# Routing of a two-expert FFN rebuilt: top-8 instructions pick the experts, TensorE accumulates the ranks, VectorE computes the slots

## The chip, the cores and the metric

The kernel runs on one core of a Trainium2 chip, as one launch. The metric is the device time of one execution in microseconds (us). The engines are TensorE (PE in the profile, its weight loads PEld), VectorE (DVE), ScalarE (ACT), GpSimd (POOL) and SyncE (SP, which only issues DMAs here).

## The reference

```python
# x: (2, 128, 32, 32), per batch 1024 tokens of 128 channels
x = x + conv_ref(_ln_c(x), W, b)                   # a Sinkhorn-like attention, 2 normalisations
t = _to_tokens(x)
t = t + ffn_ref(_ln_t(t), Wg, bg, W1, b1, W2, b2)  # 8 experts, the best 2 per token
...
gate_logits = xf @ Wg + bg
top_w, top_i = jax.lax.top_k(gate_logits, 2)
top_w = jax.nn.softmax(top_w, axis=-1)
w_dense = jnp.sum(jax.nn.one_hot(top_i, E) * top_w[..., None], axis=1)
for e in range(E):                                 # H = 512
    h = jax.nn.gelu(xf @ W1[e] + b1[e], approximate=False)
    out = out + w_dense[:, e:e + 1] * (h @ W2[e] + b2[e])
```

conv_ref makes q, k and v (with biases) from the normalised x, logits of 1024 x 1024 per batch, a logsumexp by rows (u), one by columns with u added (vpot), and multiplies the plan exp(logits + u + vpot) by v.

## The kernel before, in words

Every engine has its own program, written out in order; semaphores tie them together, and nothing reorders them.

**Attention.** It goes batch by batch (b = 0, 1). The row stage of a batch has eight tiles of 128 rows: TensorE makes the logits (`row_logits`, L502, six products of 512 columns), VectorE copies them to `s_rows` and takes the minima (`row_guard`, L930), ScalarE takes exponentials and sums (`row_exps`, L745). TensorE writes to three PSUM buffers in turn, so the logits of a tile wait for the row_guard three tiles back. Then `row_logsumexp`, `spread_lse` and `copy_lse` bring the row results to all partitions. The column stage has eight tiles too: TensorE transposes (`col_logits`, L526), VectorE adds and takes minima (`col_logit`, L946), ScalarE takes exponentials (`col_exps`, L768), TensorE multiplies by v (`plan_v`, L544). In batch 0's column stage stands also the channel normalisation of batch 1's input (its halves are u = 2 and u = 3): `norm_mean`, `norm_var` on TensorE (L468, L472), `norm_square`, `norm_seed` on ScalarE, `centre`, `norm` on VectorE.

**Routing.** Batch 0 is routed inside the attention of batch 1, batch 1 inside the FFN. TensorE transposes x to tokens in `ps_a` (`route_tokens`, L560) and makes gate logits (`route_gate`, L568). VectorE takes mean and variance and a first guess of the reciprocal root (`route_stats`, `route_moments`, `route_seed`); GpSimd refines it (`route_rstd`, 14 dependent steps, sets `rstd_done`); ScalarE writes the normalised tokens (`route_norm`, L778; `xf_done` rises once per half of the tiles, tiles 4 to 7 first). VectorE picks two experts in 14 dependent steps (`route_pick`). TensorE makes ranks within a tile and counts (`route_rank`, L576 and L577, two products). VectorE gets expert totals and their number of 128-row tiles; GpSimd makes prefixes over tiles and the slot of every token and choice (`route_slots`, sets `slots_done`), then scatters token rows to HBM in 16 indirect DMAs per batch (L430): eight for tiles 4 to 7, eight for tiles 0 to 3 once the second `xf_done` (batch 1: `xf_copied`) is there. `route_map` gives each FFN tile its expert.

**FFN.** 23 tiles per batch (TB), 46 in all, in steps p. TensorE at step p: `hidden(p)` (L663), the transpose `tokens(p + 2)` (L586), `outputs(p - 1)` (L672). tokens needs the tile's load by SP (L305), which waits for all 16 scatters of the batch. ScalarE: `gelu` and a copy of the transposed tokens. VectorE: `add_bias(p - 2)` (L1161), then `first_weights(p + 2)` (L1089), a copy of the expert's first weights; what else stands in a step is in `within(p, place)`, place 0 ahead of first_weights and place 1 behind it. tokens(0) and tokens(1) stand in TensorE's program between plan_v of tiles 6 and 7 of batch 1.

**Return.** ScalarE stores the results of batch 0's tiles; when all are stored, GpSimd starts gathering them back (L443) and scattering the results of batch 1's tiles (L438), in one row of 39 indirect DMAs. Of batch 1, the load of tile 31 and later waits for the scatter eight tiles back. Then the last loads, `scale_first`, `combine`, `mix` and the stores.

## Time and profile before

| | |
|---|---|
| median of 3 runs | 236.38 us (236.15 to 237.61) |
| the profiled execution | 236.1 us, its span 234.2 us |
| busy: PE, PEld | 198.5 us (85%), 157.6 us (67%) |
| busy: DVE, ACT, POOL | 121.6 us (52%), 136.9 us (58%), 90.0 us (38%) |
| chain that ended last | PE 42%, POOL 19%, issue 13%, DMA 11%, DVE 9%, ACT 4% |
| mean granted TensorE clock | 0.948 of full speed |

All times inside the execution count from the start of the span. Busy shares are averages over stages; what ends a wait is read in the stage. "Issue" is time in which an engine waited for nothing that the profile shows.

### The profile page before, as it was taken

To read this page: it belongs to the slowest core of one execution; us is meant where nothing else is said; L and a number is where in the kernel's file an instruction comes from. 1 tells how busy PE (TensorE), PEld (TensorE's weight loads), DVE (VectorE), ACT (ScalarE), POOL (GpSimd) and SP (SyncE) were. 2 spreads that over 40 slices of the span, in tenths; PEclk is the share of its full clock that TensorE was granted. 3 is DMA by queue.
4 is the path that set the end of the run, shared out by engine and by line. 5 is a ranking of instruction groups with operands and counts; after the bars stand their busy time and mean duration, and the time that the engine had idled before them with its cause. 6 is when DMAs were issued, how large, how long until landed. Compare 5 with 4: busy or idle time off the path is not lost.

```text
span 234.2 us, 4380 instructions
## 1 busy us (share of the span) xinstructions
PE 198.5 (85%) x1252; PEld 157.6 (67%) x1252; DVE 121.6 (52%) x347; ACT 136.9 (58%) x371; POOL 90.0 (38%) x192
## 2 busy tenths in 40 slices
PE   3897996999999956997399999999499899999423
PEld 0375874555568753563179999998499799998201
DVE  0276886587578987675037675333133223331535
ACT  2366696785624967546024886666276566666532
POOL 8100000000003127777103137777007777777730
PEclk9999999999999997999769999999999999999855
DMA  5999980000000000111221222322411232321193
GB/s 123 352 206 206 356 308 3 3 0 0 3 0 0 0 3 13 45 56 56 78 56 36 69 70 79 105 89 84 109 42 45 79 93 81 93 84 55 55 282 110
DMA packets 25702, 20.65 MB, mean 88 GB/s; under 512 B 4064, under 2 KB 21728, under 8 KB 25680
## 3 DMA queue, kind: packets, MB, share of 16 engines
q1 hardware_dynamic: 19520, 14.13, 22.3%
q0 software_dynamic: 2272, 4.67, 6.2%
q10 hardware_dynamic: 3888, 1.58, 2.5%
q8 instruction: 11, 0.18, 0.3%
q14 instruction: 11, 0.09, 0.1%
HBM read 11.18 MB, written 9.20 MB: 87 GB/s over the span
## 4 chain that ended last, share of the span: by engine, by line
PE 42%; POOL 19%; issue 13%; DMA 11%; DVE 9%; ACT 4%; SPq 1%; DVEq 0%; POOLq 0%; ACTq 0%
POOL xs_scratch L430 13%; PE ps_s L663 9%; PE ps_s L672 8%; PE ps_o L544 6%; PE ps_s L502 5%; DMA xs_sb<-xs_scratch 2%; DMA conv_wt_sb<-conv_wt 2%; DMA lse_bc<-ys_scratch 2%; DVE s_rows L930 2%; DMA xs_scratch<-seeds,slot_of 2%; PE ps_a L472 2%; DMA ys_scratch<-xn,xs_sb 2%; PE ps_o L502 2%; POOL ys_scratch L438 2%; PE ps_s L526 1%
## 5 line engine op out<-in xcount | busy, mean ns | idle before, releaser
L834 ACT ACTIVATE plan<-ps_s,w_now 128x128 f32<-128x128 f32 x184 | 52.6, 369 | 34.5 <-PE ps_s L663 34.5
L672 PE MATMUL ps_s<-w_sb,plan 128*128 x368 | 49.5, 278 | 0.4 <-ACT plan L834 0.4
L663 PE MATMUL ps_s<-xt_sb,w_now 128*128 128x128 f32 x368 | 49.7, 279 | 0.0
L663 PEld LDWEIGHTS ps_s<-xt_sb,w_now 128*128 128x128 f32 x368 | 45.7, 195 | 1.1 <-issue 1.0
L672 PEld LDWEIGHTS ps_s<-w_sb,plan 128*128 128x128 f32 x368 | 44.7, 192 | 1.1 <-issue 0.6
L1161 DVE TENSOR_TENSOR xn<-ps_s,b_sb 128x128 f32<-128x128 f32 x46 | 13.4, 292 | 57.1 <-PE ps_s L672 55.4
L430 POOL DMA_INDIRECT xs_scratch<-seeds,slot_of x32 | 31.5, 984 | 10.3 <-issue 9.1
L544 PE MATMUL ps_o<-plan,vs_sb 128*128 128x512 f32 x64 | 33.1, 643 | 1.9 <-ACT plan L768 1.1
L373 POOL TENSOR_TENSOR rsq<-rsq 128x8 f32<-128x8 f32 x6 | 1.3, 210 | 80.8 <-DVE rsq L999 80.5
L745 ACT ACTIVATE plan<-s_rows,row_min 128x1024 f32<-128x1024 f32 x16 | 18.5, 1153 | 14.0 <-DVE s_rows L930 13.0
L438 POOL DMA_INDIRECT ys_scratch<-xn,xs_sb x23 | 22.3, 972 | 7.0 <-issue 7.0
L768 ACT ACTIVATE plan<-negz,col_min 128x1024 f32<-128x1024 f32 x16 | 18.3, 1145 | 10.2 <-PE ps_o L544 7.7
L946 DVE CUSTOM_DVE_ANT_0 negz<-ps_s,lse_bc 128x1024 f32<-128x1024 f32 x16 | 19.4, 1222 | 8.7 <-PE ps_s L526 6.3
L443 POOL DMA_INDIRECT negz<-ys_scratch,slot_of x16 | 15.8, 986 | 16.3 <-DMA ys_scratch<-xn 11.8
L526 PEld LDWEIGHTS ps_s<-ident,s_rows 128*128 128x128 f32 x128 | 15.2, 145 | 10.1 <-issue 5.3
L544 PEld LDWEIGHTS ps_o<-plan,vs_sb 128*128 128x128 f32 x64 | 11.8, 205 | 13.1 <-issue 10.9
L1089 DVE COPY w_now<-w_sb 128x516 f32 x46 | 19.9, 434 | 1.1 <-issue 1.1
L526 PE MATMUL ps_s<-ident,s_rows 128*128 128x128 f32 x128 | 17.1, 282 | 3.7 <-DVE col_min L946 3.7
L586 PE MATMUL ps_o<-ident,xs_sb 128*128 128x128 f32 x44 | 12.2, 278 | 4.5 <-DMA xs_sb<-xs_scratch 4.3
L930 DVE TENSOR_SCALAR_CACHE_REDUCE s_rows<-ps_s 128x1024 f32<-128x1024 f32 x12 | 14.7, 1223 | 1.7 <-PE ps_s L502 0.6
L827 ACT ACTIVATE xt_sb<-ps_o 128x128 f32<-128x128 f32 x44 | 13.0, 295 | 2.7 <-PE ps_o L586 2.7
L586 PEld LDWEIGHTS ps_o<-ident,xs_sb 128*128 128x128 f32 x44 | 6.4, 145 | 5.2 <-DMA xs_sb<-xs_scratch 5.2
(152 smaller groups left out, 248.9 us busy)
## 6 DMA issues: line engine op xcount, KB each, us to landing
w_sb<-w SPq DMA_DIRECT2D x2, 2048.0 KB, 16.1
xs_sb<-xs_scratch SPq DMA_DIRECT2D x23, 64.5 KB, 1.8
xs_scratch<-zeros SPq DMA_DIRECT2D x1, 1472.0 KB, 9.6
xs_sb<-xs_scratch SPq DMA_DIRECT2D x23, 64.0 KB, 1.9
ys_scratch<-xn ACTq DMA_DIRECT2D x23, 64.0 KB
x_sb<-x SPq DMA_DIRECT2D x4, 256.0 KB, 5.2
lse_bc<-ys_scratch SPq DMA_DIRECT2D x4, 256.0 KB, 4.2
xs_scratch<-negz SPq DMA_DIRECT2D x1, 774.0 KB, 14.6
```

Source lines behind the costliest of these rows:

```text
L430: pool.indirect_dma_start(to, bass.IndirectOffsetOnAxis(slot_of[:, b, k, i:i + 1], 0), row, None)\
L438: pool.indirect_dma_start(ys1_dram, bass.IndirectOffsetOnAxis(xs_sb[:, g % ROWS, C:C + 1].bitcast(I32), 0), ys1_sb[:, g % RING, :], None). ...
L526: mm = pe.transpose(ps_s[:, i % 2, k // (NT // 2), tile(k % (NT // 2))], s_rows[:, k, tile(i)], ident[:, :])
L544: mm = pe.matmul(ps_o[:, h, :], vs_sb[:, j % 2, :], plan[:, j % 2, cols(h)], start=(i == 0), stop=(i == NT - 1))
L586: pe.transpose(token_bank(g), xs_sb[:, g % ROWS, 0:C], ident[:, :]).then_inc(xs_tr, 1)
L663: mm = pe.matmul(ps_h[:, g % 2, tile(k)], w1_now[:, g % RING, tile(k)], xt_sb[:, g % 2, :], start=True, stop=True)
L672: mm = pe.matmul(ps_y[:, g % 2, :], act_g[:, g % 4, tile(k)], w2_sb[:, bass.ds(expert[g], 1), k, :].rearrange("p o c -> p (o c)"), start=( ...
L745: act.activation(plan[:, j % 2, :], s_rows[:, j % NT, :], ACT.Exp, bias=row_min[:, j:j + 1], scale=-1.0, accum_out=row_sum[:, j:j + 1])\
L834: ins = act.activation(act_g[:, g % 4, tile(k)], ps_h[:, g % 2, tile(k)], ACT.Gelu, bias=w1_now[:, g % RING, H + k:H + k + 1])
L930: dve.tensor_scalar(s_rows[:, j % NT, :], row_buf(j % NT).rearrange("p h n -> p (h n)"), 0.0, BIG, ALU.add, ALU.min, accum_out=row_min[:, ...
L946: dve.tensor_tensor_reduce(out=negz[:, j % 2, :], in0=ps_s[:, j % 2].rearrange("p h n -> p (h n)"), in1=lse_bc[:, j // NT, :], scale=1.0, ...
L1089: dve.tensor_copy(w1_now[:, g % RING, :], w1_sb[:, bass.ds(expert[g], 1), :].rearrange("p o h -> p (o h)"))\
```

## The change

The routing is rewritten and moved:

- `route_pick`: per batch, VectorE runs eight `max` (the 8 greatest of a token's 8 logits, sorted) and eight `max_index` instead of the reductions and comparisons.
- `route_rank`: ten float32r products instead of two, which accumulate ranks with the prefixes over tiles, and the totals, in `rank_bank`, a part of `ps_a`'s second bank.
- `route_slots` is on VectorE (seven dependent steps), the prefixes on GpSimd are gone. `route_map` takes two more steps over.
- `route_rstd` of batch 1 is on VectorE (ten dependent steps); that of batch 0 stays on GpSimd.
- Places: in batch 1's row stage pick stands behind tile 3 and slots behind tile 4; TensorE's ranks stand ahead of the logits of the last tile; ScalarE's first four route_norm stand behind tile 2 instead of 4. In the FFN pick moves from steps 4 to 6 to step 2, route_norm from 4 to 7 to 2 to 5, ranks from step 7 to the end of step 4, slots to step 5, route_map from 8 to 6.
- Attention: `norm_var(2)` and `norm_var(3)` each move up by a place in batch 0's column stage; in batch 1, five products without use (`keep_warm`) stand behind spread_lse.

```diff
 def route_rank(b):                                    # TensorE
     pe.wait_ge(sel_done, b + 1)
     pe.wait_ge(xf_done, 2 * b + 1)
-    chosen = gl[:, CHOSEN, :, :].rearrange("p t e -> p (t e)")
-    pe.matmul(ps_a[:, 1, 0:NT * E], before[:, :], chosen, start=True, stop=True)
-    pe.matmul(ps_a[:, 1, NT * E:2 * NT * E], ones[:, :], chosen, start=True, stop=True).then_inc(rank_mm, 1)
+    pe.matmul(rank_bank[:, E:], ones_r[:, :], chosen[:, :], start=True, stop=False)
+    pe.matmul(rank_bank[:, 0:E], before_r[:, :], chosen[:, 0:E], start=False, stop=False)
+    pe.matmul(rank_bank[:, E:NT * E], before_r[:, :], chosen[:, E:], start=False, stop=False)
+    for t in range(2, NT + 1):
+        mm = pe.matmul(rank_bank[:, t * E:], ones_r[:, :], chosen[:, 0:(NT + 1 - t) * E], start=False, stop=(t == NT))
+    mm.then_inc(rank_mm, 1)
...
     for i in range(NT):                               # TensorE, row stage
+        if b >= 1 and i == NT - 1:
+            route_rank(b - 1)
         row_logits(b, i)
...
-    if b >= 1:
-        route_rank(b - 1)
...
+        norm_var(2 * b + 2)
+    else:
+        keep_warm(5, ps_a[:, 1, 2 * P:3 * P])
...
-            if i < 2:
-                norm_var(u + i)
+            if i == 0:
+                norm_var(u + 1)
...
-    if p == 7:
-        route_rank(B - 1)
     if 1 <= p <= G:
         outputs(p - 1)
+    if p == 4:
+        route_rank(B - 1)
...
-                    if b >= 1 and i == 4:              # ScalarE
+                    if b >= 1 and i == 2:
                         for k in range(NT // 2, NT):
                             route_norm(b - 1, k)
...
-    if 4 <= p < 8:
+    if 2 <= p < 6:
         for i in range(2):
-            route_norm(B - 1, (2 * (p - 4) + i + NT // 2) % NT)
+            route_norm(B - 1, (2 * (p - 2) + i + NT // 2) % NT)
...
+    def route_rstd():                                 # VectorE, batch 1
+        var, y, z = (rsq[:, k, :] for k in range(3))
+        for _ in range(3):
+            chained(dve.scalar_tensor_tensor, z, y, -0.5, y, ALU.mult, ALU.mult)
+            chained(dve.tensor_tensor, z, z, var, ALU.mult)
+            chained(dve.scalar_tensor_tensor, y, z, 1.5, y, ALU.add, ALU.mult)
+        after_last()
+        dve.scalar_tensor_tensor(rsq[:, 3, :], moments[:, :, 0], -1.0, y, ALU.mult, ALU.mult).then_inc(rstd_done, 1)
...
+    def route_pick(b, part):
         if part == 0:
...
+        elif part == 1:
+            after_last()
+            for i in range(NT):
+                ins = dve.max(top8[:, i, :], gl[:, LOG, i, :])
...
+        elif part == 2:
+            after_last()
+            for i in range(NT):
+                ins = dve.max_index(top8_at[:, i, :], top8[:, i, :], gl[:, LOG, i, :])
...
+    def route_slots(b):
+        tiles, ends, base = (tiles_e[:, k, :] for k in range(3))
+        in_expert, total = rank_bank[:, 0:NT * E].rearrange("p (t e) -> p t e", e=E), rank_bank[:, NT * E:]
+        dve.wait_ge(rank_mm, b + 1)
...
-                    if i in PICK_TILES:
...
+                    if i == 3:
+                        for part in range(4):
+                            route_pick(b - 1, part)
+                    if i == 4:
+                        route_slots(b - 1)
...
             route_seed(b)
+            route_rstd()
             route_gate(b)
-        elif p in (4, 5, 6):
...
+        elif (p, place) == (2, 0):
+            route_pick(b, 0)
+            route_pick(b, 1)
+        elif (p, place) == (2, 1):
+            route_pick(b, 2)
+            route_pick(b, 3)
+        elif (p, place) == (4, 1):
             copy_normed(b, 0)
-        elif (p, place) == (7, 1):
-            for part in range(4):
-                route_rank(b, part)
+        elif (p, place) == (5, 0):
+            route_slots(b)
...
```

VectorE's program in batch 1's row stage, behind the reduction of tile 3 (L930, `s_rows`), stands before the change like this (`gl` and `gs` are the routing's logits and small columns; each row is an instruction, and "xN" N of them):

```order
L930 TENSOR_SCALAR s_rows,row_min<-ps_s 128x1024 x2
L971 TENSOR_TENSOR gl<-gl,rsq 128x64
L971 TENSOR_TENSOR gl<-gl,gate_b_sb 128x64
L971 TENSOR_REDUCE gs<-gl 128x8
L971 TENSOR_TENSOR gl<-gl,gs 128x64
L930 TENSOR_SCALAR s_rows,row_min<-ps_o 128x1024
L971 TENSOR_TENSOR gl<-gl,e_rank 128x64
L971 TENSOR_REDUCE gs<-gl 128x8
L971 TENSOR_TENSOR gl<-gl,gs 128x64
L971 SCALAR_TENSOR_TENSOR gl<-gl 128x64
L971 TENSOR_REDUCE gs<-gl 128x8
L930 TENSOR_SCALAR s_rows,row_min<-ps_s 128x1024
```

The steps of the pick lie between the reductions of tiles 4 to 7, four or five at a time. At the same place in the changed program (L914 is now the reduction):

```order
L955 TENSOR_TENSOR gl<-gl,gate_b_sb 128x64
L1016 MAX top<-gl 128x8 x8
L1022 MAX_INDEX top_at<-top,gl 128x8 x8
L955 TENSOR_TENSOR gl<-e_nos,top_at 128x128
L1031 TENSOR_TENSOR chosen<-gl 128x64
L1033 TENSOR_TENSOR gs<-top 128x8
L914 TENSOR_SCALAR s_rows,row_min<-ps_s 128x1024
L955 TENSOR_TENSOR cmp<-ps_a,tile_starts 128x64
L955 TENSOR_REDUCE tiles_e<-cmp 128x8
L955 TENSOR_TENSOR cmp<-e_below,tiles_e 128x64
```

The whole pick now stands ahead of the reduction of tile 4, and the slots, of which three steps are shown, between it and the reduction of tile 5.

TensorE's program in batch 0's column stage, from the second mean product (L468) on, before (L472 is norm_var):

```order
L468 MATMUL ps_a<-x_sb,mean_w 128x512
L526 MATMUL ps_s<-ident,s_rows 128x128 x8
L544 MATMUL ps_o<-plan,vs_sb 128x512 x2
L472 MATMUL ps_a<-sq,mean_w 128x512
L526 MATMUL ps_s<-ident,s_rows 128x128 x8
```

and in the changed program (L446 the mean, L450 norm_var, L504 the transposes, L522 plan_v):

```order
L446 MATMUL ps_a<-x_sb,mean_w 128x512
L450 MATMUL ps_a<-sq,mean_w 128x512
L504 MATMUL ps_s<-ident,s_rows 128x128 x8
L522 MATMUL ps_o<-plan,vs_sb 128x512 x2
L450 MATMUL ps_a<-sq,mean_w 128x512
```

The first variance product moved ahead of the transposes of tile 2, and the second to the place where the first had been.

VectorE's program in the FFN, from the end of step 1 (L1007 copies the gate logits, L1161 is add_bias, L1089 first_weights), before:

```order
L999 TENSOR_SCALAR rsq<-rsq 128x8
L1007 COPY gl<-ps_o 128x64
L263 TENSOR_LOAD tile_map
L1161 ISA
L1161 TENSOR_TENSOR xn<-ps_s,b_sb 128x128
L1089 ISA
L1089 COPY w_now<-w_sb 128x516
```

and in the changed program (L1004, L1150 and L1080 are the same three):

```order
L955 SCALAR_TENSOR_TENSOR rsq<-rsq 128x8
L997 SCALAR_TENSOR_TENSOR rsq<-moments,rsq 128x8
L1004 COPY gl<-ps_o 128x64
L269 TENSOR_LOAD tile_map
L1150 ISA
L1150 TENSOR_TENSOR xn<-ps_s,b_sb 128x128
L955 TENSOR_TENSOR gl<-gl,rsq 128x64
L955 TENSOR_TENSOR gl<-gl,gate_b_sb 128x64
L1016 MAX top<-gl 128x8 x8
L1080 ISA
L1080 COPY w_now<-w_sb 128x516
L1022 MAX_INDEX top_at<-top,gl 128x8 x8
```

The ten steps of route_rstd (the last two are shown) came in ahead of the gate copy, and the first half of the pick between add_bias and first_weights of step 2.

## Rows read from the trace of the kernel before

**Rows 1.** Chain that ended last, in order of time: start us, us, what.

```profile
109.56 0.96 POOL xs_scratch L430
110.83 2.41 DMA xs_scratch<-seeds,slot_of
```

**Rows 2.** Timeline of TensorE: start us, us, what, [idle before <- what ended it].

```profile
90.33 1.86 PE L526 MATMUL ps_s<-ident,s_rows 128*128 128x128 f32 x8 [2.26 <-DVE col_min L946]
...
108.16 1.96 PE L544 MATMUL ps_o<-plan,vs_sb 128*128 128x512 f32 x4 [0.22 <-DVE vs_sb L957]
115.08 0.47 PE L586 MATMUL ps_s<-ident,xs_sb 128*128 128x128 f32 x1 [4.96 <-DMA xs_sb<-xs_scratch]
...
116.10 3.62 PE L544 MATMUL ps_o<-plan,vs_sb 128*128 128x512 f32 x4
...
162.62 1.06 PE L663 MATMUL ps_s<-xt_sb,w_now 128*128 128x128 f32 x8
166.99 0.33 PE L586 MATMUL ps_o<-ident,xs_sb 128*128 128x128 f32 x1 [3.31 <-DMA xs_sb<-xs_scratch]
```

**Rows 3.** Timeline of GpSimd: refining, first scatters of each batch, gathers.

```profile
77.09 0.25 POOL L381 TENSOR_SCALAR rsq<-rsq 128x8 f32<-128x8 f32 x1
...
91.61 1.20 POOL L430 DMA_INDIRECT xs_scratch<-seeds,slot_of  x1 [0.62 <-POOL slot_of L403]
...
143.57 1.08 POOL L430 DMA_INDIRECT xs_scratch<-seeds,slot_of  x1 [0.54 <-POOL slot_of L403]
...
175.62 0.99 POOL L443 DMA_INDIRECT negz<-ys_scratch,slot_of  x1 [11.78 <-DMA ys_scratch<-xn]
...
224.36 0.95 POOL L443 DMA_INDIRECT negz<-ys_scratch,slot_of  x1 [0.31 <-issue]
```

**Rows 4.** Timeline of VectorE, row stage of batch 1 and step 1 of the FFN.

```profile
72.04 0.64 DVE L989 BATCH_NORM_AGGREGATE moments<-stats 128x2 f32<-128x6 f32 x8
72.72 0.17 DVE L971 TENSOR_SCALAR rsq<-moments 128x8 f32<-128x8 f32 x1
...
76.54 1.23 DVE L930 TENSOR_SCALAR_CACHE_REDUCE s_rows<-ps_s 128x1024 f32<-128x1024 f32 x1
...
79.05 0.22 DVE L971 TENSOR_TENSOR gl<-gl,rsq 128x64 f32<-128x64 f32 x1
79.31 0.22 DVE L971 TENSOR_TENSOR gl<-gl,gate_b_sb 128x64 f32<-128x64 f32 x1
...
84.65 1.22 DVE L930 TENSOR_SCALAR_CACHE_REDUCE s_rows<-ps_s 128x1024 f32<-128x1024 f32 x1
...
125.99 0.23 DVE L1007 COPY gl<-ps_o 128x64 f32<-128x64 f32 x1 [0.26 <-PE ps_o L568]
```

**Rows 5.** Timeline of TensorE: the last row tile, the gate products, step 4.

```profile
80.42 0.62 PE L502 MATMUL ps_s<-qk_hi 128*128 128x512 f32 x2
...
124.10 1.85 PE L568 MATMUL ps_o<-gate_wc,x_sb 128*128 128x8 f32 x16
...
129.68 1.06 PE L663 MATMUL ps_s<-xt_sb,w_now 128*128 128x128 f32 x8
```

**Rows 6.** Timeline of ScalarE: the normalised tokens of batch 0.

```profile
80.32 1.49 ACT L778 ACTIVATE seeds<-ps_a,rsq 128x128 f32<-128x128 f32 x4
...
98.82 0.44 ACT L778 ACTIVATE seeds<-ps_a,rsq 128x128 f32<-128x128 f32 x1
```

**Rows 7.** Timeline of TensorE, column stage of batch 0.

```profile
39.13 1.09 PE L526 MATMUL ps_s<-ident,s_rows 128*128 128x128 f32 x8 [1.47 <-DVE col_min L946]
...
43.11 1.02 PE L472 MATMUL ps_a<-sq,mean_w 128*128 128x512 f32 x2
```

**Rows 8.** Windows: stretch, its length, busy time by engine, then PEclk (granted clock).

```profile
90.50:93.50 3.00, 3.00 (x10) 2.12 (x10) 2.58 (x7) 2.88 (x6) 2.00 (x4) 0.50 0.06 20
114.50:121.00 6.50, 5.64 (x13) 3.28 (x14) 1.24 (x3) 0.56 (x2) 0.00 (x0) 0.50 0.35 95
166.00:168.00 2.00, 1.01 (x8) 0.95 (x9) 0.00 (x0) 0.28 (x1) 0.00 (x0) 1.00 0.52 127
```

167 lines of the change are left out of this document (64 added, 103 removed).

## The prediction

> **What bounds the kernel now.** I read the chain of waits first, since the shares of busy time (PE 85%) mix stages with different limits. From about 91 to 111 us the chain is GpSimd, issuing sixteen scatters of batch 0's tokens one every 1.27 us; behind the last come its landing (2.41 us) and the first loads [rows 1]. TensorE's timeline shows who waits: its program has the first two token transposes ahead of the last plan_v, so after plan_v of tile 6 it stands idle for 4.96 us, and plan_v of tile 7 then runs in 3.62 us where tile 6 took 1.96 [rows 2]. The windows say why: from 114.5 to 121 us the granted clock is 0.50, the lower of its two levels, 1.2 GHz [rows 8]. The same happens once more: the transpose of tile 23, the first of batch 1, comes 3.31 us late at 166.99, because batch 1's scatters started only at 143.57 [rows 2, 3]. From 175.62 on GpSimd is the row that everything else follows: 39 gathers and scatters back to back, the last issued at 224.36 [rows 3]. The first of them waits 11.78 us for batch 0's last stored result. So whatever brings the results of batch 0's 23 tiles forward brings the end forward by as much, and nothing in the change touches that row itself.
>
> The two waits for scatters are thus the prize, 4.96 and 3.31 us, with the slow clock behind the first on top. The question is what else ends them, and what the moved work costs where it now stands.
>
> **The change part by part.** All times are of the profiled execution, 236.1 us with its surroundings, 234.2 of span; it lies 0.3 under the median of 236.38, which I neglect.
>
> *Variance products, batch 0's column stage.* norm_var(2) stands behind plan_v of tile 0 and costs TensorE some 1.0 us there at 43.11, between products that follow each other without a gap. It moves ahead of the transposes of tile 2, in front of which TensorE idles 1.47 us [rows 7]; what hides it is that wait for VectorE. ScalarE gets its variances earlier by the same amount. Bounds: nothing, if another wait fills the gap, and 1.1. I take **-0.9**, near the whole product, as TensorE is the busy side there.
>
> *The pick in the row stage.* The reduction of tile 3 starts at 76.54, lasts 1.23 and so ends at 77.8; GpSimd has the refined root ready at 77.34, so VectorE need not wait for it [rows 3, 4]. Two chained steps cost 0.26 each (start to start of the two at 79.05 and 79.31). No row shows max or max_index. The nearest are the eight bn_aggr, 0.64 us together, 0.08 each, which too are independent, small and of a few elements; the other end is a chained step, 0.26. I take 0.08, because only the first of each eight waits. Sixteen make 1.3, with 0.5 before and 0.6 behind them (two chained steps and a short one) the pick is 2.4 us and ends at 80.2. The reduction of tile 4 follows to 81.4 [rows 4].
>
> The Trainium skill speaks against this price, in VectorE: DVE Perf Modes: its section on two Vector instructions with no wait between them counts the index search as two, a load of values and the search, and its section on where the cycles go (for N=2048 bf16) gives an instruction about 150 cycles of fixed cost. By that 24 instructions would cost, as an estimate, 0.16 us each at 0.96 GHz or some 4 us with their elements, 2.7 more per batch, and the sum below would be 235.3. The bn_aggr row, 0.08 each, disagrees with the fixed cost; no row here shows the search, so the rule stays as a rival.
>
> *Ranks and slots.* TensorE reaches the ranks when the logits of tile 6 end, where the last tile's now start, 80.42. Ten small products at the rate of the gate's sixteen (1.85 us, 0.12 each) take 1.2, so 81.6 [rows 5]. ScalarE's four route_norm, 1.49 us, which must have emptied the bank, start behind row_exps of tile 2 and are done before that [rows 6]. VectorE then has seven chained steps, 1.9 us: slots at 83.5. Before they were there at 91.0, 0.62 ahead of the first scatter [rows 3]. That is 7.5 us earlier, but it is not the gain, for two reasons.
>
> First, the second eight scatters need tiles 0 to 3 normalised. These four route_norm have not moved: they stand one by one behind col_exps of tiles 0 to 3, the last ending at 98.82 + 0.44 = 99.3 [rows 6]. The first eight scatters go from 84.1 to 94.3 (8 x 1.27), then GpSimd waits. The ninth started before at 110.83 - 7 x 1.27 = 101.9 [rows 1]. So the wait changes its owner from GpSimd to ScalarE's place in the column stage, and at most 101.9 - 99.4 = 2.5 us come out.
>
> Second, the reductions of tiles 5 to 7 now queue behind pick and slots on VectorE: three of 1.22 us from 83.5 end at 87.2, where the last ended before at 84.65 + 1.22 = 85.9 [rows 4]. The column stage, and with it those route_norm, slips 1.2 us or so. keep_warm is to fill the gap in which TensorE's clock fell at 90.5; 3.0 us there are at 0.50 [rows 8], so it can give back up to 1.5. But the reductions' delay makes TensorE idle about 3 us ahead of the column transposes, in the same stage, and a fall there costs the same. I take nothing, bounds 0 and -1.5.
>
> Ninth scatter at 99.4 + 1.2 = 100.6, so scatters, loads and first transposes are 101.9 - 100.6 = **1.4** earlier (rounded up), bounds 0 and 2.5.
>
> *The clock behind the wait.* plan_v of tile 6 ends at 110.0 + 1.2 = 111.2, the transposes come at 115.08 - 1.4 = 113.7: idle 2.5 instead of 4.96 us. The idle of 3.31 at 166.99 left the clock at 1.00, that of 4.96 did not [rows 2, 8]. If it stays up, plan_v of tile 7 saves 3.62 - 1.96 = 1.7; the first hidden products at half rate ran beside the residual additions and give little more. I take **-2.0**, bounds 0 and -2.8 (half of the 5.64 busy at half rate).
>
> *First steps of the FFN.* route_rstd's ten chained steps on VectorE, 0.17 each with some 0.04 between, add 2.0 us behind step 1, so the gate copy that began at 125.99 [rows 4] ends at 128.0. Queued behind it are add_bias(0), and then, ahead of first_weights of tile 4, half of the pick (0.5 + 0.64). The weights are there at 130.0; hidden(4) started at 129.68 [rows 5], so TensorE waits 0.35. The second half of the pick, 1.3, delays add_bias(1) to 131.75, for which outputs(3) waits, some 0.7 more. Ten rank products take 1.2 where two took 0.5: 0.6. Together **+1.6**; bounds 0.6 (only the products) and 2.5.
>
> *Batch 1's scatters.* Ranks after step 4 at about 133.9, slots 1.9 later, first scatter at 136.4 instead of 143.57: 7.2 earlier [rows 3]. Their second half needs copies that VectorE makes in step 6, 9 us after the first. So tile 23 could be transposed at 159.8; TensorE wants it behind hidden(21), 162.62 + 0.9 = 163.5, later by the 1.6 above. The wait is gone and the next thing that is late is nothing but TensorE's own row: 166.99 - 163.5 = **-3.5**, bounds -3.5 and, if something holds the scatters, 0.
>
> The rest (float32r copies of two constants on GpSimd at the start, two more steps in route_map beside waits of VectorE, route_norm two steps earlier on ScalarE, which waits for TensorE in every step) I cost at nothing: cover is there of more than a microsecond each time.
>
> Sum: 236.1 - 0.9 - 1.4 - 2.0 + 1.6 - 3.5 = **229.9 us**.
>
> **The rivals.**
>
> *The clock falls in spite of the shorter wait.* For it: the idle of 2.26 us ahead of 90.33 was followed by 0.50, so 2.5 can be enough [rows 2, 8]. Against it: the 3.31 that did nothing. Then the 2.0 stay: 231.9. The Trainium skill, TensorE: Matmul & The Clock Gate, Part 1, has the same two levels and makes the gate follow how busy the array has recently been; the trace agrees, with 0.50 after two idles and 1.00 after a third.
>
> *keep_warm wins.* The clock holds through the row and column stage too, all 1.5 come back: 228.4. Against it the longer idle ahead of the column transposes.
>
> *The small instructions are dear, and it gets slower.* Place: VectorE behind the reduction of tile 3, where the reductions of tiles 4 to 7 queue, and step 2 of the FFN, where add_bias and first_weights queue. If the search for the index takes two instructions, there are 24, and at a chained step's 0.26 they cost 6.2 instead of 1.3: 4.9 per batch, 9.8 in all, 239.7. It decides from 6.2 us in all, which is 0.28 each for 16 or 0.18 for 24. Against it: the bn_aggr at 0.08 [rows 4].
>
> *They are half dear.* At 0.17, what a short step of 8 elements lasts [rows 4], 24 cost 4.1: 2.8 per batch more, at the same two places, 235.5. Against it again the bn_aggr. It is where the rule of VectorE: DVE Perf Modes in the Trainium skill would lead.
>
> *The second wait stays.* The scatters of batch 1 start earlier, but their second half or the loads behind them are held: 229.9 + 3.5 = 233.4. It is the case in which half of the change doesn't do what it says.
>
> **How the numbers follow.** The forecast 0.42, the clock falls 0.22, keep_warm wins 0.10, second wait stays 0.10, half dear 0.08, dear and slower 0.08. The likeliest is the forecast, **229.9 us**. From 228.0 (keep_warm, and a little less in the FFN) to 234.5 (the second wait, with the variance product gaining nothing) only the two dear cases are left out, with the tails of the others: the range. About 1% is what a measurement of this kernel tells from no change, so faster means under 234.0: the first four cases but for a part of the fourth, 0.79; within 1%: that part and half dear, 0.13; slower 0.08.
>
> **What would show it.** Right: sixteen max and max_index lasting some 0.08 each; slots near 83 and a gap of some microseconds between the eighth and ninth scatter of batch 0; the last row reduction a microsecond later against the start of the stage; idle ahead of the first transposes of 2 to 3 us with a granted clock of 1.00 behind it; waits of TensorE for w1_now and y_done in steps 4 and 5; no idle ahead of tile 23; the row of 39 on GpSimd unchanged at some 50 us. Wrong: a first transpose as late as before (ScalarE's route_norm even later), 0.50 behind the wait, or reductions and first_weights that queue for more than 2 us behind the pick.

## The result, and the profile of the changed kernel

The changed kernel took 231.29 us (median of 4 executions, 228.66 to 233.8) against 237.0 for the kernel before on the same chip; the ratio is 0.967, 95% interval 0.959 to 0.975. Executions that are longer at a lower granted clock, here 233.8 and 233.05, count in the medians of this document and not in its ratios. The profiled execution is that of 228.66 us, with a span of 226.7, 7.5 less than before.

These milestones, all starts in us from the beginning of the span, split the 7.5 us. The fourth column is a second profile of the changed kernel, used further down.

| start of | before | after | after, again | interval before / after / again |
|---|---|---|---|---|
| batch 0's first row product | 22.15 | 20.77 | 22.49 | 22.15 / 20.77 / 22.49 |
| batch 1's first row reduction | 69.18 | 66.60 | 68.39 | 47.03 / 45.83 / 45.90 |
| transpose of tile 0 | 115.08 | 110.51 | 112.39 | 45.90 / 43.91 / 44.00 |
| hidden(1) | 122.20 | 115.62 | 117.30 | 7.12 / 5.11 / 4.91 |
| hidden(8) | 137.78 | 133.49 | 135.14 | 15.58 / 17.87 / 17.84 |
| hidden(22) | 168.18 | 160.26 | 161.97 | 30.40 / 26.77 / 26.83 |
| first gather | 175.62 | 167.69 | 170.71 | 7.44 / 7.43 / 8.74 |
| end of span | 234.2 | 226.7 | 229.8 | 58.6 / 59.0 / 59.1 |

The five intervals from the second to the sixth row are what the change touches: -1.20, -1.99, -2.01, +2.29 and -3.63 give -6.5 us, the second profile gives as much, and the prediction had -6.2. The first row is not the change's: see the repeats.

VectorE's timeline of batch 1's row stage answers to [rows 4]:

```profile
75.35 0.22 DVE L955 TENSOR_TENSOR gl<-gl,gate_b_sb 128x64 f32<-128x64 f32 x1
75.61 0.65 DVE L1016 MAX8 top<-gl 128x8 f32<-128x8 f32 x8
76.29 0.09 DVE L1022 MATCH_VALUE_LOAD top_at<-top,gl 128x8 f32 x1
76.36 0.16 DVE L1022 FIND_INDEX8 top_at<-top,gl 128x8 uint32<-128x8 f32 x1
76.44 0.07 DVE L1022 MATCH_VALUE_LOAD top_at<-top,gl 128x8 f32 x1
...
77.51 0.29 DVE L955 TENSOR_TENSOR gl<-e_nos,top_at 128x128 f32<-128x128 f32 x1
...
81.05 0.29 DVE L1049 TENSOR_REDUCE slot_of<-gl 128x16 int32<-128x128 f32 x1
...
83.53 1.22 DVE L914 TENSOR_SCALAR_CACHE_REDUCE s_rows<-ps_s 128x1024 f32<-128x1024 f32 x1
```

The eight MAX8 take 0.65 us together, 0.08 each: one lasts 0.15, but the next starts 0.07 behind it. Each max_index is two instructions, a load of values and the search, which last 0.07 and 0.16, and a pair starts every 0.15 us (76.29 to 76.44): 1.2 for eight. The pick lasts from 75.09 to 78.06, and the last reduction starts 16.93 us behind the stage's first, where it was 15.47 before.

GpSimd's timeline, to be held against [rows 3]:

```profile
82.20 1.19 POOL L408 DMA_INDIRECT xs_scratch<-seeds,slot_of  x1 [7.48 <-DVE slot_of L1049]
...
91.29 0.96 POOL L408 DMA_INDIRECT xs_scratch<-seeds,slot_of  x1 [0.31 <-issue]
97.62 0.96 POOL L408 DMA_INDIRECT xs_scratch<-seeds,slot_of  x1 [5.37 <-ACT seeds L762]
...
130.03 1.00 POOL L408 DMA_INDIRECT xs_scratch<-seeds,slot_of  x1 [20.75 <-DVE slot_of L1049]
...
167.69 0.98 POOL L421 DMA_INDIRECT negz<-ys_scratch,slot_of  x1 [17.53 <-DMA ys_scratch<-xn]
...
216.94 0.94 POOL L421 DMA_INDIRECT negz<-ys_scratch,slot_of  x1 [0.30 <-issue]
```

Batch 0's scatters begin 9.4 us earlier, but the ninth only 4.35 (2.6 of either is the earlier start of the whole row stage): GpSimd stands idle for 5.37 us until ScalarE has normalised tile 3 (96.90 + 0.44). Batch 1's begin 13.5 us earlier, 7.0 of it against hidden(1). The row of 39 gathers and scatters is what it was, 49.25 us from the first to the last (48.74 before).

TensorE's timeline answers to [rows 2]:

```profile
106.32 1.95 PE L522 MATMUL ps_o<-plan,vs_sb 128*128 128x512 f32 x4 [0.29 <-DVE vs_sb L941]
110.51 0.33 PE L567 MATMUL ps_s<-ident,xs_sb 128*128 128x128 f32 x1 [2.23 <-DMA xs_sb<-xs_scratch]
...
111.42 1.89 PE L522 MATMUL ps_o<-plan,vs_sb 128*128 128x512 f32 x4
...
125.65 1.15 PE L656 MATMUL ps_s<-w_sb,plan 128*128 x8 [1.19 <-DVE xn L1150]
126.56 0.28 PE L553 MATMUL ps_a<-chosen,ones_r 128*128 128x64 f32 x1
...
126.89 0.92 PE L557 MATMUL ps_a<-chosen,ones_r 128*128 128x56 f32 x7
127.67 1.14 PE L647 MATMUL ps_s<-xt_sb,w_now 128*128 128x128 f32 x8
...
160.26 1.06 PE L647 MATMUL ps_s<-xt_sb,w_now 128*128 128x128 f32 x8
161.16 0.27 PE L567 MATMUL ps_o<-ident,xs_sb 128*128 128x128 f32 x1
```

The wait ahead of the first transposes is 2.23 us instead of 4.96, and plan_v of tile 7 behind it runs at full rate, 1.89 instead of 3.62. In step 4 outputs(3) waits 1.19 us for add_bias(1) on VectorE (it starts 1.46 us behind the transpose ahead of it, outputs(2) 0.11), and the ten rank products take 1.1. At 161.16 the transpose of tile 24 follows its predecessors with no gap; nothing waits at tile 23 either. The windows (length, busy time by engine, granted clock) show the clock in the two stretches in which [rows 8] had 0.50:

```profile
88.00:91.50 3.50, 1.64 (x11) 1.16 (x10) 3.30 (x7) 2.31 (x4) 2.58 (x4) 1.00 0.12 37
91.50:94.50 3.00, 3.00 (x14) 1.78 (x13) 2.67 (x10) 2.09 (x6) 0.75 (x1) 1.00 0.14 44
110.00:116.00 6.00, 4.80 (x27) 3.39 (x28) 1.80 (x4) 1.86 (x7) 0.00 (x0) 1.00 0.43 111
```

### The profile page after: what moved, and what is told of

Same layout as the page of the kernel before. It is cut to its first block, busy times and chain, and to the rows that moved or that the text cites. A ratio compares the mean times of both kernels' runs of the same rounds, so it can differ in the third digit from the quotient of the medians.

```text
span 226.7 us, 4436 instructions
## 1 busy us (share of the span) xinstructions
PE 196.6 (87%) x1274; PEld 157.2 (69%) x1274; DVE 124.4 (55%) x391; ACT 136.5 (60%) x371; POOL 79.3 (35%) x161
## 4 chain that ended last, share of the span: by engine, by line
PE 54%; DVE 12%; DMA 10%; issue 10%; POOL 6%; ACT 5%; SPq 1%; DVEq 0%; POOLq 0%; ACTq 0%
PE ps_s L656 14%; PE ps_s L647 14%; PE ps_o L522 7%; PE ps_s L480 5%; POOL xs_scratch L408 3%; PE ps_s L504 3%; DMA conv_wt_sb<-conv_wt 2%; DMA xs_sb<-xs_scratch 2%; DVE s_rows L914 2%; DMA lse_bc<-ys_scratch 2%; POOL ys_scratch L416 2%; DMA ys_scratch<-xn,xs_sb 2%; PE ps_o L480 2%; PE ps_o L567 2%; PE ps_a L462 2%
## 5 line engine op out<-in xcount | busy, mean ns | idle before, releaser
L647 PE MATMUL ps_s<-xt_sb,w_now 128*128 128x128 f32 x368 | 49.1, 276 | 0.0
L408 POOL DMA_INDIRECT xs_scratch<-seeds,slot_of x32 | 31.1, 973 | 42.4 <-DVE slot_of L1049 28.2
L647 PEld LDWEIGHTS ps_s<-xt_sb,w_now 128*128 128x128 f32 x368 | 44.8, 192 | 0.6 <-issue 0.5
L1150 DVE TENSOR_TENSOR xn<-ps_s,b_sb 128x128 f32<-128x128 f32 x46 | 13.4, 291 | 53.8 <-PE ps_s L656 51.4
L522 PE MATMUL ps_o<-plan,vs_sb 128*128 128x512 f32 x64 | 30.6, 600 | 2.4 <-ACT plan L752 1.8
L930 DVE CUSTOM_DVE_ANT_0 negz<-ps_s,lse_bc 128x1024 f32<-128x1024 f32 x16 | 19.4, 1221 | 7.5 <-PE ps_s L504 5.2
L376 POOL TENSOR_TENSOR rsq<-rsq 128x8 f32<-128x8 f32 x3 | 0.6, 199 | 63.6 <-DVE rsq L984 63.5
L504 PEld LDWEIGHTS ps_s<-ident,s_rows 128*128 128x128 f32 x128 | 14.6, 141 | 10.6 <-issue 5.3
L1080 DVE COPY w_now<-w_sb 128x516 f32 x46 | 20.0, 436 | 0.6 <-issue 0.6
L504 PE MATMUL ps_s<-ident,s_rows 128*128 128x128 f32 x128 | 16.6, 274 | 3.9 <-DVE s_rows L914 2.8
L522 PEld LDWEIGHTS ps_o<-plan,vs_sb 128*128 128x128 f32 x64 | 10.9, 190 | 12.4 <-issue 10.0
L914 DVE TENSOR_SCALAR_CACHE_REDUCE s_rows<-ps_s 128x1024 f32<-128x1024 f32 x12 | 14.6, 1223 | 1.5 <-PE ps_s L480 0.6
L446 PE MATMUL ps_a<-x_sb,mean_w 128*128 128x512 f32 x8 | 6.0, 841 | 3.9 <-DMA x_sb<-x 3.9
```

The source lines that it names most:

```text
L408: pool.indirect_dma_start(to, bass.IndirectOffsetOnAxis(slot_of[:, b, k, i:i + 1], 0), row, None)\
L504: mm = pe.transpose(ps_s[:, i % 2, k // (NT // 2), tile(k % (NT // 2))], s_rows[:, k, tile(i)], ident[:, :])
L522: mm = pe.matmul(ps_o[:, h, :], vs_sb[:, j % 2, :], plan[:, j % 2, cols(h)], start=(i == 0), stop=(i == NT - 1))
L647: mm = pe.matmul(ps_h[:, g % 2, tile(k)], w1_now[:, g % RING, tile(k)], xt_sb[:, g % 2, :], start=True, stop=True)
L914: dve.tensor_scalar(s_rows[:, j % NT, :], row_buf(j % NT).rearrange("p h n -> p (h n)"), 0.0, BIG, ALU.add, ALU.min, accum_out=row_min[:, ...
L930: dve.tensor_tensor_reduce(out=negz[:, j % 2, :], in0=ps_s[:, j % 2].rearrange("p h n -> p (h n)"), in1=lse_bc[:, j // NT, :], scale=1.0, ...
```

## The experiments

Each kernel ran against the kernel before on one chip; its ratio to that is given with its 95% interval. Within one kernel the time varies by some 1%, so stages are compared by intervals between milestones of the traces. Line numbers shift by a few from kernel to kernel.

### The changed kernel again, and the kernel before again

No edit.

> The changed kernel once more, with nothing edited. Theory (three pieces of the time belong to the execution and not to the program): batch 0's first row product at 21 to 23 us instead of 20.8, the stretch from batch 1's last row reduction's start to its first column reduction either 4.4 us or 5.4 to 5.7, the landing of the last stored FFN tile 2.4 to 4.1 us behind its issue; the median of undisturbed runs 229 to 231.5, so that the profile of the changed kernel that was read first lies at the low end. Rival (the changed kernel begins 1.4 us earlier by its program): 20.8 again, and runs near 228.7.

> The kernel before the change once more, nothing edited, for one profile. Theory (the start differs from execution to execution): batch 0's first row product anywhere from 20.8 to 23.1 us; the wait of 3.3 us at tile 23 and the 5.0 us ahead of the first transpose of sorted rows are there again, and the granted clock reads 0.50 behind the latter. Rival (each program has its own start): 22.1 to 22.2 us.

Measured: 231.1 us, ratio 0.970 (0.964 to 0.977), for the changed kernel; the profile of the one before took 239.91. The first row product came at 22.49 and 22.37 us, against 20.77 in the first profile of the changed kernel and 22.15 before; over all profiles below it is 21.7 to 23.1. The two variance products at the start show where it comes from, first in the first profile, then in the second (TensorE's timelines):

```profile
8.53 1.98 PE L450 MATMUL ps_a<-sq,mean_w 128*128 128x512 f32 x4 [0.66 <-ACT sq L700]
```

```profile
8.78 3.78 PE L450 MATMUL ps_a<-sq,mean_w 128*128 128x512 f32 x4
```

The same four matmuls at the same place take 1.98 or 3.78 us. So 1.4 us of the first profile's gain is the moment at which TensorE reached its full rate in that execution, not the change.

GpSimd's first gather, which waits for batch 0's last store, shows a second such piece: it starts 2.4 us behind the store's issue in the first profile (165.26 to 167.69), 3.7 in the second (166.98 to 170.71). The DMA queues in the 1.3 us from the issue on (queue and kind: packets, MB, share of 16 engines), first profile, then second:

```profile
q10 hardware_dynamic: 144, 0.07, 16.7%
```

```profile
q10 hardware_dynamic: 135, 0.06, 15.7%
q8 instruction: 1, 0.02, 4.7%
```

The store is the 144 packets on q10. In the second profile a packet of 16 KB on another queue, q8, starts 0.86 us behind the issue, and nine of the store's packets start only when it has ended, 1.8 us behind the issue, where the others had all started by 1.2.

In the kernel before, run again, the first transposes waited 4.86 us, with a granted clock of 0.52 from 114.5 to 121, and the wait at tile 23 came again at 3.33 us, but this time the clock fell behind it; here are TensorE's row and the window (same columns as above):

```profile
166.94 0.48 PE L586 MATMUL ps_o<-ident,xs_sb 128*128 128x128 f32 x1 [3.33 <-DMA xs_sb<-xs_scratch]
```

```profile
168.00:170.00 2.00, 2.00 (x11) 2.00 (x11) 0.58 (x2) 0.00 (x0) 0.00 (x0) 0.50 0.70 157
```

In [rows 8] the clock was 1.00 behind the same wait. So one profile does not tell whether the clock falls behind a wait of 3.3 us.

### The variance products put back

```diff
                     norm_mean(2 * b + 3)
-                    norm_var(2 * b + 2)
...
-                        if i == 0:
-                            norm_var(u + 1)
+                        if i < 2:
+                            norm_var(u + i)
```

> The changed kernel with batch 1's two variance products put back behind the first and second plan product of batch 0's column stage; all else as changed. Theory (those two products stood in the chain of that stage): the time from batch 0's first row product to batch 1's first row reduction goes from 45.8 us back to 47.0 (it was 47.03 before the change), and the whole time rises by 0.9 to 1.2 us. Rival (the 1.2 us came from TensorE's speed in that stretch, which differs from execution to execution, and not from the order): the stretch stays at 45.8 and the time within 0.3 us. What is also read here: batch 0's first row product, 20.8 us from the start in the changed kernel and 22.2 before, if the 1.4 us belongs to the program it is 20.8 again, if it differs from execution to execution it may be either.

Measured: 232.94 us, ratio 0.986 (0.977 to 0.994). The stretch from batch 0's first row product to batch 1's first reduction is 47.06 us, as before the change; in the eleven other profiles of the changed order it is 45.8 to 45.9. The order is worth 1.2 us there, and TensorE's rows tell of what it is made; the kernel before, then the changed one, then this one:

```profile
46.56 1.02 PE L472 MATMUL ps_a<-sq,mean_w 128*128 128x512 f32 x2
47.42 1.04 PE L526 MATMUL ps_s<-ident,s_rows 128*128 128x128 f32 x8
...
51.57 1.96 PE L544 MATMUL ps_o<-plan,vs_sb 128*128 128x512 f32 x4 [0.52 <-DVE vs_sb L957]
```

```profile
48.98 1.95 PE L522 MATMUL ps_o<-plan,vs_sb 128*128 128x512 f32 x4 [0.22 <-DVE vs_sb L941]
```

```profile
51.38 1.95 PE L522 MATMUL ps_o<-plan,vs_sb 128*128 128x512 f32 x4 [0.52 <-DVE vs_sb L940]
```

The second variance product's old place is empty in the changed kernel, 0.86 us (46.56 to 47.42), and the wait for VectorE's `vs_sb` two plan products later is 0.3 shorter. The whole time rose by more, about 1.6% against the second series of the changed kernel. In this profile 1.3 us of it stands at the border of batch 1's row and column stage (5.67 us from the last row reduction to the first column reduction, 4.39 in the changed kernel), where the granted clock was 0.60 and 0.55 (86 to 90 us). Three profiles below that keep the changed order show the same, 5.4 to 5.8 us, so the border does not tell of this edit; the mean clock was 0.954 to 0.962 in its four executions, 0.968 and 0.965 in the two profiles of the changed kernel, and where the rest of the rise comes from stays open.

### Without the five idle products

```diff
-                else:
-                    keep_warm(5, ps_a[:, 1, 2 * P:3 * P])
```

> The changed kernel without the five idle products behind batch 1's row stage. Theory (they kept TensorE at full clock at the head of that column stage): the granted clock reads 0.50 from about 90 to 93 us as it did before the change, the first plan products take 2.8 us and more instead of 1.96, and tile 6's plan product comes 0.7 us later against the first column reduction; the whole time rises by about 0.7 us, less what the wait for the scatters swallows, as the first transpose of sorted rows waits 2.2 us for data and the scatters do not depend on the products: 0 to 0.7. Rival (as the prediction had it, they give nothing): the column stage keeps its length.

Measured: 231.08 us, ratio 0.974 (0.966 to 0.982). The column stage, first to last reduction, is 17.14 us instead of 16.43, and the first plan products take 2.67 us instead of 1.96 (TensorE's timeline):

```profile
90.79 1.97 PE L504 MATMUL ps_s<-ident,s_rows 128*128 128x128 f32 x8 [2.17 <-DVE col_min L928]
92.69 2.67 PE L522 MATMUL ps_o<-plan,vs_sb 128*128 128x512 f32 x4
```

The window over them has the granted clock that [rows 8] had there, 0.50:

```profile
92.00:94.00 2.00, 2.00 (x6) 1.18 (x5) 1.72 (x5) 1.83 (x5) 1.52 (x2) 0.50 0.12 37
```

Five products buy 0.7 us in this stage; the whole times (0.974 against 0.970) cannot show it. The transpose of tile 0 came 44.6 us behind the first row reduction, 43.9 with them, so hardly any of it was swallowed. Here the clock also fell behind the wait of 2.19 us ahead of the first transposes (0.50 from 116 to 118 us), which the expectation did not have. It costs 1.1 to 1.3 us more of this profile (6.24 from the transpose of tile 0 to hidden(1), 4.91 and 5.11 in the changed kernel).

### The normalisations moved into the row stage

```diff
                         for k in range(NT // 2, NT):
                             route_norm(b - 1, k)
+                    if b >= 1 and i in (3, 4):
+                        for k in range(2 * (i - 3), 2 * (i - 2)):
+                            route_norm(b - 1, k)
...
-                    if b >= 1 and i < NT // 2:
-                        route_norm(b - 1, i)
```

> The changed kernel with ScalarE's normalisation of batch 0's tiles 0 to 3 moved from behind the column exponentials of tiles 0 to 3 to behind the row exponentials of tiles 3 and 4. Theory (the second eight scatters were held by these normalisations, the ninth stood 5.4 us idle and the first transpose of sorted rows 2.2 us): the ninth scatter follows the eighth with no idle time at about 91 us instead of 97.6, the transpose's wait of 2.2 us is gone, and the whole time falls by 1.9 to 2.2 us. Rival (another wait ends there as late, the column stage's own end or the loads of the sorted rows): the scatters move up, and the first transpose gains less than 0.5 us. Rival two: ScalarE becomes late in the row stage and gives back 0.5 us or more there.

Measured: 226.8 us, ratio 0.955 (0.945 to 0.964). GpSimd's eighth and ninth scatter, and TensorE's first transposes:

```profile
93.70 0.96 POOL L408 DMA_INDIRECT xs_scratch<-seeds,slot_of  x1 [0.31 <-issue]
94.97 0.96 POOL L408 DMA_INDIRECT xs_scratch<-seeds,slot_of  x1 [0.30 <-issue]
```

```profile
107.53 3.93 PE L522 MATMUL ps_o<-plan,vs_sb 128*128 128x512 f32 x8
111.30 0.38 PE L567 MATMUL ps_s<-ident,xs_sb 128*128 128x128 f32 x2
```

Both waits are gone, GpSimd's 5.37 and TensorE's 2.23, and the row stage is no longer than it was (16.94). From the last column reduction to the transpose of tile 0 it is 3.6 us instead of 6.2, and to hidden(1) 8.0 instead of 11.3. The profiled execution took 229.91 us, 3.1 above the median: its first row product came at 23.12, the border of the stages took 5.42, and the first gather started 3.7 us behind the last store. What held the transposes in the changed kernel was ScalarE's place for four small instructions, and it is worth 3 us.

### The normalisations one step later

```diff
-                    if b >= 1 and i < NT // 2:
-                        route_norm(b - 1, i)
+                    if b >= 1 and 1 <= i <= NT // 2:
+                        route_norm(b - 1, i - 1)
```

> The changed kernel with the normalisation of batch 0's tiles 0 to 3 one column step later, behind the column exponentials of tiles 1 to 4. Theory (the clock falls when TensorE waits as long as it did before the change, and stayed up only because the wait became 2.2 us): the ninth scatter comes 2.6 us later, the first transpose of sorted rows waits 4.8 us, the granted clock reads 0.50 behind that wait, the last plan product takes 3.6 us instead of 1.9, and hidden(1) starts 4.6 us later against the first column reduction (32.3 us behind it instead of 27.7): the time rises by 4.6. Rival (the length of that wait doesn't set the clock, or the idle products keep it up): 0.9 and more behind the wait, 30.3 us, the time rises by 2.6 alone.

Measured: 236.0 us, ratio 0.989 (0.983 to 0.996), some 2% above the changed kernel. hidden(1) starts 32.5 us behind the first column reduction. TensorE's timeline and the window:

```profile
114.71 1.06 PE L567 MATMUL ps_s<-ident,xs_sb 128*128 128x128 f32 x2 [5.24 <-DMA xs_sb<-xs_scratch]
115.56 3.62 PE L522 MATMUL ps_o<-plan,vs_sb 128*128 128x512 f32 x4
118.97 1.92 PE L647 MATMUL ps_s<-xt_sb,w_now 128*128 128x128 f32 x8
```

```profile
114.50:121.00 6.50, 6.18 (x16) 3.83 (x17) 1.62 (x3) 0.63 (x3) 0.00 (x0) 0.50 0.35 86
```

These are the lines of the kernel before, brought back by a wait alone: the ninth scatter comes 2.6 us later behind the first, and hidden(1) 4.8 later. The theory holds and the rival falls.

### Batch 1's routing at its former steps

```diff
-                elif (p, place) == (2, 0):
-                    route_pick(b, 0)
-                    route_pick(b, 1)
-                elif (p, place) == (2, 1):
-                    route_pick(b, 2)
-                    route_pick(b, 3)
+                elif p in (4, 5):
+                    route_pick(b, 2 * (p - 4) + place)
...
-                if p == 4:
+                if p == 6:
                     route_rank(B - 1)
```

The slots go to step 7, the copies and the map behind them to steps 6 and 8. The ranks stand at the end of step 6, a little ahead of where they were, and ScalarE's normalisations stay at steps 2 to 5.

> The changed kernel with batch 1's pick, rank products and slots put back to FFN steps 4 to 7, the pick in four parts over two steps. Theory (the rebuilt routing alone ends the wait at tile 23, and the early, bunched pick only costs there): outputs(3) no longer waits 1.2 us for VectorE, hidden(1) to hidden(8) falls from 17.9 us by about 1.2, the scatters of batch 1 begin near 134 us and end near 154, still ahead of tile 22, and the whole time falls by about 1.2 us. Rival (the pick costs the same wherever it stands, since VectorE is behind by its whole length): no change within 0.4. Rival two (the scatters now come too late): a wait of 1 us or more again near tile 23, and the time is the same or rises by up to 2.

Measured: 229.61 us, ratio 0.969 (0.959 to 0.978): no difference from the changed kernel that the times can show. In the trace hidden(1) to hidden(8) takes 16.18 us instead of 17.87, outputs(3) does not wait, and nothing waits at tile 23, though the scatters begin only at 133.77. In this execution the first gather started 4.1 us behind the issue of the last store, 1.6 more than in the first profile of the changed kernel, which gave most of the gain back; a packet on q8 stands in the store's way here too. So the wait at tile 23 goes with the rebuilt routing; moving the pick up was not needed for that and costs 1.7 us of TensorE's time. Against hidden(1) the scatters still begin 4.8 us earlier than before the change, and 3.66 of that is the way from the first rank product to the first scatter: 7.13 us before (136.44 to 143.57), 3.47 here (130.30 to 133.77).

### Both edits together

The edits of the two kernels above that moved the normalisations into the row stage and batch 1's routing back.

> The normalisation of batch 0's tiles 0 to 3 in the row stage and batch 1's pick, ranks and slots at FFN steps 4 to 7, together. Theory (two separate pieces of the chain): both gains add, hidden(1) 8.0 us behind the last column reduction (11.3 in the changed kernel), hidden(1) to hidden(8) 16.2 us (17.9): 3.3 and 1.7, and the time is 224 to 226 us with 0.8 to 1.3 us given back at tile 31 where the sorted rows of batch 1 wait for GpSimd. Rival (the second gain is swallowed by that wait at tile 31): 225.5 to 227, no better than the first edit alone.

Measured: 226.63 us, ratio 0.959 (0.953 to 0.965). In the trace both gains are there: 8.0 us from the last column reduction to hidden(1), 16.2 from there to hidden(8), a profiled time of 225.35, with a wait of 1.39 at tile 31. The median is no better than with the first edit alone, so whether the second adds to the time stays open.

### The slots behind the row stage

```diff
-                        if i == 4:
-                            route_slots(b - 1)
                 row_logsumexp(b, 0)
+                if b >= 1:
+                    route_slots(b - 1)
                 row_logsumexp(b, 1)
```

> The changed kernel with batch 0's seven slot instructions moved from behind VectorE's fifth row guard to behind the first row log-sum, where VectorE stands idle for 2.8 us. Theory (VectorE is the bound of batch 1's row stage, and each microsecond of routing put into it is paid in full): the time from the first to the last row reduction falls from 16.9 us by 1.8, the first scatter comes 3.8 us later, the scatters then run one behind the other and the first transpose of sorted rows comes 42.7 us behind the first row reduction (43.9 in the changed kernel) with a wait of 2.8 us ahead of it instead of 2.2; the time falls by about 1.3. Rival (the row stage is bound by TensorE or ScalarE just as well): its length stays within 0.4 us of 16.9, and the time rises. Rival two (the longer wait brings the clock down): the gain is lost behind the wait, no change or up to 1 us more.

Measured: 230.9 us, ratio 0.978 (0.970 to 0.986). The row stage falls from 16.93 to 14.93 us, so VectorE is its bound and the slots cost 2.0 there. The transpose of tile 0 comes 42.4 us behind the first row reduction, 1.5 earlier. Then the second rival takes it all; TensorE's timeline and two windows:

```profile
110.53 0.33 PE L567 MATMUL ps_s<-ident,xs_sb 128*128 128x128 f32 x1 [2.63 <-DMA xs_sb<-xs_scratch]
111.26 0.47 PE L567 MATMUL ps_s<-ident,xs_sb 128*128 128x128 f32 x1 [0.40 <-DMA xs_sb<-xs_scratch]
111.52 3.35 PE L522 MATMUL ps_o<-plan,vs_sb 128*128 128x512 f32 x4
114.71 1.05 PE L647 MATMUL ps_s<-xt_sb,w_now 128*128 128x128 f32 x8
```

```profile
110.00:111.00 1.00, 0.33 (x1) 0.14 (x1) 0.00 (x0) 0.10 (x1) 0.00 (x0) 1.00 0.46 128
...
112.00:113.00 1.00, 1.00 (x2) 0.34 (x1) 0.00 (x0) 0.04 (x1) 0.00 (x0) 0.50 0.46 132
```

The wait is 2.63 us instead of 2.23, the clock falls, and plan_v of tile 7 takes 3.35 us instead of 1.89: 1.5 us back.

### Two fewer gathers ahead of the last scatter

On the kernel with both edits:

```diff
-            GATHERED_EARLY = TOP * NT * (QUARTERS - 1) // QUARTERS
+            GATHERED_EARLY = TOP * NT * (QUARTERS - 1) // QUARTERS - 2
```

> The kernel with both edits (normalisations in the row stage, batch 1's pick at FFN steps 4 to 7), and two fewer gathers of batch 0's rows among batch 1's scatters on GpSimd: ten early and six late instead of twelve and four. Theory (from its first gather GpSimd works with no idle time, 39 DMA instructions at 1.26 us each, so the end is set by when it begins and how many stand ahead of the last scatter): the last scatter comes 41.7 us behind the first gather instead of 44.1, unless TensorE's pace ends it first, whose wait of 1.4 us near tile 31 goes; the time falls by 1.0 to 1.4. Rival (the last gathers, two more of them behind the last scatter, end the program): no change, or up to 1 us slower.

Measured: 228.0 us, ratio 0.963 (0.955 to 0.971), 1.4 above both edits, with intervals that overlap. There is no gain, as the rival had it: GpSimd now waits up to 0.94 us for VectorE between its last scatters, the last of them still comes 44.3 us behind the first gather, and the late gathers, two more of them, hold a mix. TensorE's timeline:

```profile
217.93 0.69 PE L635 MATMUL ps_s<-ident,negz 128*128 128x128 f32 x2 [7.02 <-DVE negz L1204]
```

### The last store ahead of its GELU

On the kernel with both edits:

```diff
             def step(p):
+                if p == SECOND - 1:
+                    store_y(p - 2)
                 if p < G:
                     gelu(p)
...
-                if 2 <= p < SECOND:
+                if 2 <= p < SECOND - 1:
                     store_y(p - 2)
```

> The kernel with both edits, and the store of batch 0's last FFN tile issued by ScalarE ahead of its GELU of step 24 instead of behind it. Theory (GpSimd's first gather waits for the landing of just this store, and all that follows hangs on that gather): the store is issued 0.6 us earlier, the first gather comes 0.6 us earlier against hidden(24), and the time falls by 0.6. Rival (the landing, 2.4 to 4.1 us behind the issue, differs by more than that from execution to execution, and is bound by the transfers and not by the issue): no change that can be measured.

Measured: 224.6 us, ratio 0.951 (0.945 to 0.956). The store is issued 0.7 us behind the start of hidden(24) instead of 1.2, and the first gather comes 3.1 us behind it instead of 3.9. Of these 0.75 us the earlier issue is 0.5; the rest is the store itself, 2.42 us from issue to gather instead of 2.66. The span ends 59.7 us behind the gather, 58.6 with both edits, so this profile is no shorter; the medians differ by 2.0, with intervals that overlap.

### Idle products between the stages

On that kernel:

```diff
+                if b >= 1:
+                    pe.wait_ge(slots_done, b)
+                    keep_warm(8, ps_a[:, 1, 2 * P:3 * P])
                 for i in range(2):
                     col_logits(b, i)
```

> The kernel with three edits (normalisations in the row stage, batch 1's pick at FFN steps 4 to 7, the last store ahead of its GELU) and, new, eight idle products on TensorE ahead of batch 1's first column transposes, where it waits 2.7 us for VectorE. Theory (in some executions the clock falls behind this wait, and the stretch from the last row reduction to the first column reduction is then 5.4 to 5.8 us instead of 4.4: it fell in four of the profiles with this order and stayed up in the others): 4.4 us and a granted clock of 1.00 in that stretch, and the median is 0.3 to 0.6 us below that of the kernel with three edits. Rival (what the engine does in that wait doesn't decide it): 5.4 to 5.8 may come again, and the median is the same within 0.3; or the products delay the column transposes, and it rises.

Measured: 224.73 us, ratio 0.950 (0.944 to 0.955). The border of the stages takes 4.4 us at a clock of 1.00, but the median does not move. One profile cannot tell whether the products did it, as the clock stays up there without them in six of ten profiles. This kernel and the one before it are the fastest here, 1.7 to 2.2% under the changed kernel by the ratios.

## Why the prediction was right, and which terms were off

The time came out as forecast, and so did the chain of causes: 229.9 is 0.974 of 236.1, inside both intervals of the changed kernel. The sizes did less well, and part of the agreement is luck: two terms gained 0.3 and 0.6 us more than forecast, one cost 0.7 more, and these cancel. The first profile's 228.66 is lower by the 1.4 us at the start, which no step had and which is not the change's. Two slips stand in the working itself: 1.2 less 0.5 is 0.7 and not 0.6 for the rank products, and the scatters' 101.9 less 100.6 is 1.3 and not 1.4; they cancel.

*Variance products, -0.9.* Measured -1.20, and the kernel with them put back gives it back to 0.03. The mechanism was right, with 0.86 for the product. The other 0.3 is the shorter wait for `vs_sb` behind it, which the step had at nothing, so that the term lies outside its bounds of 0 and 1.1.

*Scatters and first transposes, -1.4.* Measured -1.99. The order of events was as said: slots 14.7 us behind the first row reduction (81.3; forecast 14.3), a gap of 5.37 us between eighth and ninth scatter, the owner of the wait ScalarE's place in the column stage. Two terms in it were mis-sized. The pick took 2.97 us instead of 2.4: the max cost the 0.08 taken from the bn_aggr, but the index search is two instructions per tile, 1.2 us for eight instead of 0.64, and the last reduction slipped 1.46 instead of 1.2. The other is "I take nothing" for keep_warm: the products are worth 0.7 us, measured by leaving them out, and this is most of the difference. The prediction's reason, that a fall ahead of the column transposes would cost the same, describes what happens in some executions (5.4 to 5.8 us at that border in four of the ten profiles that have this row stage and no idle products ahead of the transposes) and not in the others, 4.4 us. No run has the new pick without the new slots, so what each is worth there stays open.

On the pair the Trainium skill was right, in VectorE: DVE Perf Modes, section Two Vector instructions with no wait between them: the trace shows MATCH_VALUE_LOAD and FIND_INDEX8. The estimate from the fixed cost that the same page of the Trainium skill states, 0.16 us for each, agrees with the trace as the duration of one (MAX8 0.15, FIND_INDEX8 0.16) and not as its price: they overlap, and eight MAX8 take 0.08 each, a pair 0.15. The bn_aggr row, which the prediction held against the fixed cost, is of the same kind: each lasts 0.15 and the next starts 0.07 behind it.

*The clock behind the wait, -2.0.* Measured -2.01, with an idle time of 2.23 us against the 2.5 of the prediction. The later normalisations confirm the link: 5.24 us of wait and all of the old cost is back. But the choice between this case and its rival (0.42 against 0.22) is one that the executions make, so that it came out so is in part luck: behind waits of 2.2 to 2.3 us the clock stayed up in four profiles (twice the changed kernel, once each with the variance products and batch 1's routing put back) and fell in one, without the idle products; behind 2.63 it fell in its only profile, behind 4.9 to 5.2 in all three. The prediction's argument from the 3.31 that did nothing does not hold, as that wait went both ways.

*First steps of the FFN, +1.6.* Measured +2.29; this is the worst sized of the terms. Its three parts were 0.35, 0.7 and 0.6. hidden(4) came 0.1 late for its weights, not 0.35. outputs(3) started 1.35 us later behind its transpose than outputs(2) did, twice the 0.7: the second half of the pick, with the second instruction of each search in it, holds VectorE from 123.05 to 125.08, 2.0 us instead of 1.3. With the routing at its former steps 0.6 is left (16.18 against 15.58), which is the part of the rank products as forecast. So the early pick costs 1.7 and not 1.05, nearly all of it behind that one wait.

*Batch 1's scatters, -3.5.* Measured -3.63; nothing waits at tile 23. The step credited the move; the experiment shows that the rebuilt routing near its former steps is enough, and the 3.66 us that it takes off the way from ranks to scatters are more than the wait of 3.31. Most of them are the slots: 5.3 us of steps on GpSimd before (137.70 to 143.03), 1.9 on VectorE.

*GpSimd's row of 39.* Unchanged at 49.25 us, so the gain ahead of the first gather reached the end but for 0.4 us. In every profile the span ends 58.2 to 59.7 us behind that gather, but for 60.5 where gathers were moved behind the last scatter.

Of the rivals, "keep_warm wins" was half right, 0.7 of 1.5; "dear" and "half dear" fall with the rows of MAX8 and the pair; "the second wait stays" falls with the trace.

## What to carry to other kernels

When a long chain in front of a queue of DMA instructions is shortened, look at each input of that queue: here half of the scatters waited for four normalisations that the change had not moved, and moving those gave another 3 us. Small unchained instructions on VectorE cost far less than chained ones (0.08 us for a MAX8 and 0.15 for a search, against 0.26 for a chained step here), but in a stage that VectorE bounds what stands in the way is paid in full, as the 2.0 us of the slots were. A difference of 1 to 2 us in one pair of profiles can be the execution's own: compare intervals between milestones, and profile the same kernel twice.
